# Waits and queue orders changed ahead of the first attention unit, and the last values of the second batch made inside the loop

## What was changed

The row that says whether a query has any unmasked key (`any_row`) is made by ScalarE right behind its count, and VectorE's next step compares instead of taking a minimum. VectorE copies the normalized queries before it turns the first mask, and stores the second chunk's low key part before it spreads the mask. Five clock-keeping matmuls follow the first transpose. `beside` runs two steps ahead, once per chunk, and its last two steps (the last values of the second batch) run in the loop's units 0 and 1, into the bank `pv`. `turn_max(0)` is issued one chunk later; the wait for all values before unit 0 goes, and eight clock-keeping matmuls stand behind `turn_max(0)` in place of four. All nine weight scalings are done by ScalarE, after other units than before.

```diff
@@ -53,8 +53,8 @@
 RSQRT_SEED = float(0x5f375a86 - 0x40000000 - 0x00400000)
 EPS = 1e-5
 LO_BY_POOL = (1, 3, 5)
-SCALE_AFTER = (3, 5, 7, 9, 11, 13, 15)
-BESIDE_TWICE = (0, 7, 8, 9)
+SCALE_AFTER = (1, 2, 4, 6, 8, 10, 12, 14, 16)
+BESIDE_AHEAD = 2
 NPROB = 3
 NDOWN = 4
 LAG = 3
@@ -88,7 +88,7 @@
     spread = (row[:, None] == den[None]).astype(np.float32)
     skip = np.insert(np.eye(S, dtype=np.float32), QSPLIT, 0.0, axis=0)
     row_mask = np.zeros((P, S), np.float32)
-    row_mask[MROW:ROWS] = NK * skip
+    row_mask[MROW:ROWS] = skip
     halves = np.zeros((P, 2, S), np.float16)
     for h in range(2):
 
@@ -200,7 +200,7 @@
         scored max_read max_merged max_turned max_copied scores_made exps_done pv_done
         pv_masked pv_summed spread_made recip_done attn_stored
         bias_folded bias_added bias_hi_done bias_split
-        w_scaled w_scaled_late w_hi_done w_split xn_hi_done xn_split hid_hi_done hid_lo_done hid_lo_by_pool
+        w_scaled w_hi_done w_split xn_hi_done xn_split hid_hi_done hid_lo_done hid_lo_by_pool
         gates_tanh projected x1_done ffn_step xn_ready xn_turned xn_copied
         gate_made gate_biased score_tanh route_step route_done
         up_made gelu_done down_made combined out_step out_ready out_stored
@@ -230,7 +230,7 @@
 
 
         k0_bank = [st[:, 1, 0, :], st[:, 1, 1, :], misc[:, :]]
-        v_bank = [[st[:, 0, 0, :], st[:, 0, 1, :], st[:, 1, 0, :]], [st[:, 0, 1, :], st[:, 1, 0, :], st[:, 1, 1, :]]]
+        v_bank = [[st[:, 0, 0, :], st[:, 0, 1, :], st[:, 1, 0, :]], [st[:, 0, 1, :], st[:, 1, 0, :], pv[:, :]]]
         k1_bank = [st[:, 1, 1, :], misc[:, :], st[:, 0, 0, :]]
 
         def hidden_split(e):
@@ -304,8 +304,6 @@
                 nc.scalar.activation(k_pair[:, 0, 0, chunk(c)], k0_bank[c][:, 0:width(c)], ACT.Identity,
                                      bias=k_bias).then_inc(s["k_hi_made"], 1)
 
-            act.wait_ge(s["first_loaded"], 16)
-            store_k0_hi(0)
             def store_v(b, c):
                 act.wait_ge(s["v_made"], NCH * b + c + 1)
                 act.wait_ge(s["v_set"], 2)
@@ -327,6 +325,13 @@
                 nc.scalar.activation(keys[MROW:ROWS, b, p, 0:NK], keys[MROW:ROWS, b, 0, 0:NK], ACT.Copy,
                                      accum_out=masked[MROW:ROWS, b:b + 1]).then_inc(s["mask_counted"], 1)
 
+            def make_any_row(b):
+
+                act.wait_ge(s["mask_counted"], b + 1)
+                act.wait_ge(s["early_loaded"], 16)
+                nc.scalar.activation(any_row[MROW:ROWS, b, :], row_mask[MROW:ROWS, :], ACT.Copy,
+                                     scale=masked[MROW:ROWS, b:b + 1]).then_inc(s["any_row_done"], 1)
+
             def scale_weights(e):
                 act.wait_ge(w_loaded[e % STAGED], 16 * (e // STAGED + 1))
                 w = w_raw[:, e % STAGED, :, :].rearrange("p m n -> p (m n)")
@@ -339,8 +344,11 @@
                                          ring[MROW * side:MROW * (side + 1), f, 0:2 * T].rearrange("r (p t) -> r p t", p=2),
                                          ACT.Copy).then_inc(s["queries_stored"], 1)
 
+            act.wait_ge(s["first_loaded"], 16)
+            store_k0_hi(0)
+            store_k0_hi(1)
             count_masked(0, HP - 1)
-            store_k0_hi(1)
+            make_any_row(0)
             store_queries(0)
             store_queries(1)
             store_k0_hi(2)
@@ -349,7 +357,8 @@
             for c in range(NCH):
                 store_k1(c)
             count_masked(1, 1)
-            for c in range(NCH):
+            make_any_row(1)
+            for c in range(NCH - 1):
                 store_v(1, c)
             nc.scalar.activation(tanh_g[:, :], gates[0:T, :], ACT.Tanh).then_inc(s["gates_tanh"], 1)
 
@@ -370,6 +379,8 @@
                     act.wait_ge(s["pv_done"], u - NPROB + 1)
                 nc.scalar.activation(probs[:, u % NPROB, :, :], st[:, u % 2, :, 0:UW],
                                      ACT.Exp).then_inc(s["exps_done"], 1)
+                if u == 0:
+                    store_v(1, NCH - 1)
                 if u in SCALE_AFTER:
                     scale_weights(SCALE_AFTER.index(u))
 
@@ -443,6 +454,7 @@
             pe.wait_ge(s["early_loaded"], 16)
             pe.wait_ge(s["ln_done"], 1)
             nc.tensor.transpose(st[:, 0, 0, 0:T], xn[:, :], ident[0:T, 0:T]).then_inc(s["ln_turned"], 1)
+            keep_clock(5)
             pe.wait_ge(s["ln_copied"], 1)
             nc.tensor.matmul(st[:, 0, 1, 0:T], w_q, xnT[:, :], start=True, stop=True).then_inc(s["q_made"], 1)
             pe.wait_ge(ctx0_loaded[1], 16)
@@ -462,8 +474,8 @@
             make_k(0, 2, k0_bank[2])
             pe.wait_ge(s["ctx_pad_set"], 1)
             pe.wait_ge(s["wv_loaded"], 16)
+            make_v(0, 0)
             spread_any(0)
-            make_v(0, 0)
 
             def score_chunk(g):
                 b, m = divmod(g, CHUNKS)
@@ -514,7 +526,9 @@
                 if u == 0:
                     pe.wait_ge(s["key_pad_set"], 1)
                     pe.wait_ge(s["k1_stored"], 3)
-                    pe.wait_ge(s["v_stored"], NCH * B)
+                    pe.wait_ge(s["v_stored"], NCH + 1)
+                if u == 1:
+                    pe.wait_ge(s["v_stored"], NCH * B - 1)
                 if u >= 2:
                     pe.wait_ge(s["exps_done"], u - 1)
                 for i in range(2):
@@ -532,7 +546,7 @@
                 b, f = divmod(k, 2)
                 pe.wait_ge(s["exps_done"], u + 1)
                 if u == 0:
-                    pe.wait_ge(s["any_done"], B)
+                    pe.wait_ge(s["v_stored"], NCH * B)
                 if k and jj == 0:
                     pe.wait_ge(s["pv_summed"], k)
                 for i in range(2):
@@ -583,20 +597,22 @@
                     if i % 2 == 0 and c < 2:
                         pe.wait_ge(s["v_stored"], c + 2)
                     elif i % 2 == 0:
-                        pe.wait_ge(s["k1_stored"], 1)
+                        pe.wait_ge(s["any_done"], B)
                     make_v(1, c, (i % 2,))
 
-            i = 0
+            for i in range(BESIDE_AHEAD):
+                beside(i)
             for g in range(HALF_CHUNKS + 2):
                 score_chunk(g)
-                while i < min(g + 1 + sum(at <= g for at in BESIDE_TWICE), 2 * (2 * NCH + 2)):
-                    beside(i)
-                    i += 1
+                if g < HALF_CHUNKS:
+                    beside(g + BESIDE_AHEAD)
                 if g == HALF_CHUNKS - 1:
+                    pe.wait_ge(s["any_done"], 1)
+                    spread_any(1)
+                if g == HALF_CHUNKS:
                     turn_max(0)
-                    spread_any(1)
-            pe.wait_ge(s["v_stored"], NCH * B)
-            keep_clock(4, st[:, 1, 1, :])
+            pe.wait_ge(s["max_turned"], 1)
+            keep_clock(8, st[:, 1, 1, :])
             g = HALF_CHUNKS + 2
             for u in range(2 * B * UNITS):
                 score_tiles(u)
@@ -612,6 +628,8 @@
                         g += 1
                     if i == 0 and u >= 2:
                         weigh_values(u - 2)
+                    if i == 0 and u < 2:
+                        beside(HALF_CHUNKS + BESIDE_AHEAD + u)
                 if u % UNITS == UNITS - 2 and u // UNITS + 1 < 2 * B:
                     turn_max(u // UNITS + 1)
             weigh_values(2 * B * UNITS - 2)
@@ -698,21 +716,12 @@
             dve.wait_ge(s["x_loaded"], 16)
             layer_norm(s["ln_step"]).then_inc(s["ln_done"], 1)
 
-            def make_any_row(b):
-
-                dve.wait_ge(s["mask_counted"], b + 1)
-                nc.vector.tensor_scalar(any_row[MROW:ROWS, b, :], row_mask[MROW:ROWS, :], masked[MROW:ROWS, b:b + 1],
-                                        None, ALU.is_gt).then_inc(s["any_row_done"], 1)
-
             def make_any(b):
                 dve.wait_ge(s["any_spread"], b + 1)
                 nc.vector.scalar_tensor_tensor(out=any_key[:, b, :, :],
-                                               in0=pv[:, 0:S].unsqueeze(1).to_broadcast([P, 2, S]), scalar=1.0,
-                                               in1=halves, op0=ALU.min, op1=ALU.mult).then_inc(s["any_done"], 1)
-
-            dve.wait_ge(mask_loaded[0], 16)
-            nc.vector.tensor_scalar(keys[MROW:P, 0, 0, 0:NK], mask_raw[MROW:P, 0, :], 0.0, None,
-                                    ALU.is_equal).then_inc(s["mask0_made"], 1)
+                                               in0=pv[:, 0:S].unsqueeze(1).to_broadcast([P, 2, S]),
+                                               scalar=float(NK), in1=halves, op0=ALU.is_lt, op1=ALU.mult).then_inc(s["any_done"], 1)
+
             dve.wait_ge(s["ln_turned"], 1)
             nc.vector.tensor_copy(xnT[:, :], st[:, 0, 0, 0:T]).then_inc(s["ln_copied"], 1)
 
@@ -732,12 +741,14 @@
             dve.wait_ge(s["q_hi_done"], 1)
             nc.vector.tensor_tensor(q_pair[:, 1, :], q_raw[:, :], q_pair[:, 0, :],
```

(23 more changed lines are left out.)

## What the kernel has to compute

```python
def xattn(query, ctx, mask):            # H = 16 heads of 8 lanes, 56 queries, 1500 keys
    q, k, v = query @ qw.T + qb, ctx @ kw.T + kb, ctx @ vw.T + vb
    scores = einsum('bhqd,bhkd->bhqk', split(q) * scale, split(k))
    scores = where(mask[:, None] == 0, -1e9, scores)
    return merge(einsum('bhqk,bhkd->bhqd', softmax(scores), split(v))) @ ow.T + ob

x = x + tanh(g_xattn) * xattn(layernorm(x), ctx_1024, mask)
x = x + tanh(g_ffn) * ffn(layernorm(x))  # 8 experts, the top 2 weighted, and a shared one
```

## Baseline

| what | value |
|---|---|
| time, median of 3 runs | 96.48 us (96.36 to 96.75) |
| the profiled execution's own time | 96.47 us |
| its span, slowest of 8 cores | 94.6 us (91.9 to 94.6) |
| PE busy | 78.4 us (83%) |
| DVE busy | 69.6 us (74%) |
| ACT busy | 56.1 us (59%) |
| POOL busy | 52.3 us (55%) |
| chain that ended last | PE 58%, DVE 18%, DMA 12% |

### Profiler output for the unedited kernel

The page is one execution under the profiler, slowest core; times in us unless marked ns, Lnnn a source line. Parts: engine busy times, 40 slices in busy tenths (PEclk is TensorE's granted clock), DMA queues, the critical chain, the costliest instruction groups (busy, mean ns, idle before and its releaser), DMA issues.

```text
span 94.6 us, 2601 instructions; the slowest of 8 cores (91.9 to 94.6 us)
## 1 busy us (share of the span) xinstructions
PE 78.4 (83%) x1062; PEld 59.6 (63%) x1062; DVE 69.6 (74%) x151; ACT 56.1 (59%) x101; POOL 52.3 (55%) x45
## 2 busy tenths in 40 slices
PE   5950789997954988999999999985997789999930
PEld 5830657974942654666666666764776779888720
DVE  4533895899695689888998899796415868897870
ACT  5102656559971235799989998982790039995000
POOL 7412821956991470079999999999980000435000
PEclk9998557999996558999999999999999999999998
DMA  1799966799999999991635554300000000000000
GB/s 44 121 267 275 341 141 173 130 233 280 337 229 202 203 220 194 182 171 62 234 123 144 203 216 93 133 7 0 7 0 0 0 7 0 0 7 0 0 0 24
DMA packets 5492, 11.84 MB, mean 125 GB/s; under 512 B 609, under 2 KB 2881, under 8 KB 5482
## 3 DMA queue, kind: packets, MB, share of 16 engines
q1 hardware_dynamic: 5338, 11.62, 49.7%
q10 hardware_dynamic: 144, 0.07, 0.3%
HBM read 7.79 MB, written 0.06 MB: 83 GB/s over the span
## 4 chain that ended last, share of the span: by engine, by line
PE 58%; DVE 18%; DMA 12%; SPq 5%; issue 3%; ACT 0%; DVEq 0%
PE ring L492 12%; PE pv L543 12%; PE st L523 11%; DMA mask_raw<-in_mask 7%; PE st L642 6%; DMA keys<-k_pair 5%; PE ring L659 4%; SPq L266 3%; DVE max_part L761 3%; DVE any_row L704 2%; PE st L416 2%; PE pv L659 2%; PE misc L659 2%; PE misc L504 2%; DVE q_pair L731 1%
## 5 line engine op out<-in xcount | busy, mean ns | idle before, releaser
L761 DVE TENSOR_REDUCE max_part<-ring 112x1 f32<-112x512 f32 (+1 forms) x48 | 31.3, 677 | 6.1 <-PE ring L492 5.9
L371 ACT ACTIVATE probs<-st 128x896 f32<-128x896 f32 x24 | 21.8, 914 | 9.0 <-PE st L523 8.8
L492 PE MATMUL ring<-keys,qrs 121*112 121x512 f16 (+1 forms) x48 | 19.9, 428 | 1.3 <-DMA keys<-k_pair 0.7
L977 POOL TENSOR_TENSOR w_pair<-w_raw,w_pair 128x1024 f16<-128x1024 f32 x9 | 19.2, 2136 | 0.7
L543 PE MATMUL pv<-probs,v_ext 128*32 128x112 f32 (+1 forms) x384 | 14.2, 265 | 1.4 <-DVE sums L778 1.4
L523 PEld LDWEIGHTS st<-qrs,keys 121*128 121x128 f16 x192 | 12.4, 105 | 3.1 <-issue 1.1
L523 PE MATMUL st<-qrs,keys 121*128 121x112 f16 x192 | 14.3, 220 | 0.0
L975 POOL CAST w_pair<-w_raw 128x1024 f16<-128x1024 f32 x9 | 10.3, 1141 | 5.7 <-ACT w_raw L333 5.6
L543 PEld LDWEIGHTS pv<-probs,v_ext 128*32 128x32 f32 (+1 forms) x384 | 8.6, 109 | 5.2 <-issue 3.1
L981 POOL TENSOR_TENSOR hid_pair<-hid,hid_pair 128x448 f16<-128x448 f32 x3 | 3.4, 1148 | 12.4 <-DVE hid_pair L880 12.4
L492 PEld LDWEIGHTS ring<-keys,qrs 121*112 121x112 f16 x48 | 6.5, 137 | 6.0 <-DVE max_part L761 2.3
(11 more groups left out here) (129 smaller groups left out, 112.3 us busy)
## 6 DMA issues: line engine op xcount, KB each, us to landing
w_raw<-in_w SPq DMA_DIRECT2D x9, 512.0 KB, 4.6
keys<-k_pair SPq DMA_DIRECT2D x4, 375.0 KB, 7.9
keys<-k_pair SPq DMA_DIRECT2D x8, 128.0 KB, 3.0
mask_raw<-in_mask SPq DMA_DIRECT2D x2, 375.0 KB, 6.0
ctx_in<-in_ctx SPq DMA_DIRECT2D x1, 750.0 KB, 8.7
keys<-keys SPq DMA_DIRECT2D x1, 750.0 KB, 14.6
ctx_in<-in_ctx SPq DMA_DIRECT2D x2, 256.0 KB, 5.4
keys<-k_pair SPq DMA_DIRECT2D x4, 119.0 KB, 5.0
```

The lines of the kernel that those rows point to most:

```text
L371: nc.scalar.activation(probs[:, u % NPROB, :, :], st[:, u % 2, :, 0:UW], ACT.Exp).then_inc(s["exps_done"], 1)
L492: nc.tensor.matmul(ring[0:QW, g % 2, 0:width(c)], qrs[0:ROWS, b, p, :, :].rearrange("r h q -> r (h q)"), keys[0:ROWS, b, p, chunk(c)], sta ...
L761: nc.vector.tensor_reduce(max_part[:, b * PAIRS + p, c:c + 1], ring[0:QW, g % 2, 0:width(c)], AX.X, ALU.max).then_inc(s["max_read"], 1)
L977: nc.gpsimd.tensor_tensor(w_pair[:, e, :, 1, :], w, w_pair[:, e, :, 0, :], ALU.subtract).then_inc(s["w_split"], 1)
```

## Measured

The kernel now needs 1.7% more time.

The changed kernel took 98.25 us (median), the kernel before, on the same chip, 96.42 us. The ratio is 1.0172, with a 95% interval of 1.0101 to 1.0243: slower, by 1.0 to 2.4%. The prediction was 91.4 us. Medians are of all runs of a kernel; ratios and intervals, and figures marked "counted", leave out the runs in which one die (half of the cores) was over 1% longer at a lower clock, and those over 1.5% above the fastest of their kernel (98.20 us counted, for the changed kernel).

The account below looks back on a forecast made before the run. It took a serial chain of engine steps to bound the kernel up to unit 0, then TensorE at about 1.5 us a unit. Savings 1.2 + 3.2 + 0.5 + 0.8 = 5.7, less 0.6, gave 91.4 us, range 89.6 to 93.8.

Parts of the forecast that it names:

- The start: Before the first score chunk: copying the normalized queries ahead of the mask's conversion brings that chunk 1.2 us earlier.
- Before unit 0: Between first chunk and unit 0: any-row off VectorE's chain and side steps spaced save 3.2 us; unit 0 4.4 us earlier.
- The clock: Units 0 and 1: without the gap they run nearer full speed, less the added value steps, saving 0.5 us.
- The late part: Late: TensorE's 1.4 us wait for the sums goes, less two more scalings on ScalarE, 0.8 us net.
- The allowance for late DMAs: Second batch's keys or mask rows may arrive late as DMA demand comes earlier; 0.6 us taken off the saving.
- its rival: At several units: ScalarE's weight-load wait delays exponentials, keys land late; over 5 us lost, 97.2 us; slower given 0.03.

## Looking back

### Why the prediction was wrong

The main cause of the measured slowdown is one wait. The change moved ScalarE's fourth weight scaling from behind unit 9 to behind unit 6, ahead of the landing of its load, and ScalarE, which runs its list in order, held back the exponentials behind it for 6.2 us (units are the 24 rounds of the attention loop, counted from 0). With nine passes of the same size left on ScalarE but none of them waiting for a load, the kernel took 92.5 us in place of 98.2; with the scaling part of the change alone put into the kernel before, that took 99.5 us in place of 96.2.

- The start. It was said that the first chunk would come 1.2 us earlier, as the copy of the queries no longer waits behind the mask. It came at 15.59 in place of 16.63 us, 1.0 us earlier. Right, within 0.2 us.
- Before unit 0. It was said that taking the any-row (2.00 us) off VectorE and spacing the side steps would bring unit 0's scores 4.4 us earlier in all. They came at 26.96 in place of 31.73 us, 4.8 us earlier. The sum is right to 0.4 us. The any-row no longer stands between two maxima; how the gain divides among the edits was neither counted out nor tried.
- The clock. It was said that the low clock of 27 to 37 us would go, and 0.5 us with it in units 0 and 1. The clock did stay up, but from the start of unit 0's scores to unit 2's exponential the changed kernel took 32.30 - 26.96 = 5.3 us, and the kernel before 37.25 - 31.73 = 5.5. The value steps added between the chunks are the likely taker of what the clock gave, but they were not tried alone. A gain of 0.2 us in place of 0.5.
- The late part. It was said that removing VectorE's scalings would free 1.4 us of waiting for the sums, 0.8 us net. In the kernel in which ScalarE waits for no load, units 2 to 23 took 31.1 us (first to last exponential) in place of 31.5: 0.4 us. With those scalings back on VectorE, and the rest of the change kept, the wait was back on five of eight cores, at 1.0 to 1.8 us. So the mechanism is there and its net size was about half.
- The allowance for late DMAs, 0.6 us. This is the step that failed. The prediction saw that the DMAs were fully busy up to 37 us and that all demand on them came earlier, but it looked for the harm in the second batch's keys and mask rows, and made it small. TensorE waited for neither. What was late was a weight load: ScalarE waited 6.2 us for it, and TensorE lost 5.2 us of that and some 2.6 us more to the low clock behind it. The prediction named such a wait only in its rival, tied there to late keys, with an end of 97.2 us that it did not add up from rows, and gave it 0.03. The rival was half right: the wait came, the late keys did not.

How the size could have been had from the trace before: the fourth load was issued there at 30.7 us and landed 16.6 us later, at 47.3, and its scaling began at 48.79 us, so the margin was 1.5 us. The changed kernel asked for it at 39.2 us, 9.6 us earlier: 5.2 us from the earlier start of the loop and the rest from three units. The landing moved by 1.9 us only, to 45.4. So 9.6 - 1.5 - 1.9 = 6.2 us, the wait that the trace shows. (These are core 1 before and core 7 after; over the eight cores the landing was at 44.8 to 47.3 us before and at 44.2 to 46.1 after.) The 16.6 us that a 512 KB load took, against a median of 4.6 us over all nine, was the sign: a load that long is waiting for transfers ahead of it, and does not come sooner because it is wanted sooner.

What it waited for last was narrow. A 92 KB load issued just ahead of it moved as 41 packets one after another, on one of the 16 DMA engines, from 37.7 to 43.7 us in the changed kernel, and the fourth load's last packets stood behind them, while five weight loads' worth of packets had ended by 42.2 us. That this small load cost most of the 6.2 us is an estimate from those times; no run took it away.

The books of the loop, from unit 0's exponential to unit 23's: before, 68.73 - 32.72 = 36.0 us; changed, 70.49 - 27.56 = 42.9 us, which is 6.9 us more. The hole took 5.2 us of it and the low clock behind it some 2.6 (two units and a turning of maxima in 5.9 us in place of 3.2), together 7.8, with 0.9 us regained elsewhere. Against it stand the 5.2 us gained before unit 0's exponential, which leaves 1.7 us, as the two spans do (96.4 and 94.6 us, 1.8). In the kernel whose passes don't wait, the loop took 63.94 - 28.10 = 35.8 us: the gain ahead of the loop is kept to the end.

Still open: how much the value steps in units 0 and 1 bring or cost by themselves. They were not taken out alone; all that is shown is that the kernel gains with them in. Open too is what issuing the 92 KB load behind the weight loads would bring.

### What to carry to other kernels

Before a consumer of a load is moved to an earlier place in an in-order queue, compare its new time with the load's landing, and don't count on the landing to move along with it: here the consumer moved by 9.6 us and the landing by 1.9. Ask also what stands just ahead of the load. The mean busy share of the DMAs does not tell: it was 0.06 from 44 to 45 us in the kernel before, with the load still under way behind one busy DMA engine. A wait costs by the queue that it stands in: the kernel with 5.7 us of waiting for the same loads on GpSimd took 92.5 us, and the one with 6.2 us of it on the engine between two matmul stages took 98.2, the low clock after the gap included. And when a change speeds up what lies ahead of such a consumer, its margin shrinks by that much, even if it isn't touched.

### What the runs showed of the hardware

VectorE's any-row, 57 x 56 elements, took 0.25 us for the first batch and 2.00 us for the second. In the timeline of the kernel before, the long one ends as a copy of GpSimd does:

```profile
26.12 2.68 POOL L955 COPY keys<-keys 57x3000 f16<-57x3000 f16 x1
26.16 0.65 DVE L761 TENSOR_REDUCE max_part<-ring 112x1 f32<-112x476 f32 x1 [0.44 <-PE ring L492]
26.84 2.00 DVE L704 TENSOR_SCALAR any_row<-early,masked 57x56 f16<-57x56 f32 x1
```

GpSimd's copy ends at 28.80 us and the any-row at 28.84; the maximum, a reduction that reads PSUM, was not held up (0.65 us). The cast of the queries shows the same: 1.21 us, ending at 12.47, beside a GpSimd copy that ended at 12.40, and 0.22 us in the changed kernel, where no such copy ran. The Trainium skill, "SBUF — State Buffer", section "Who interferes with whom", says that one of VectorE and GpSimd blocks outright while the other holds their shared ports, and that a reduction doesn't contend; the rows agree, with 2.00 us and 0.65. On ScalarE the any-row took 0.34 us beside the same kind of copy.
